# One bfloat16 token number, seven accumulation banks, a last tile in halves and an earlier routing schedule

**Profile.** One profiled execution on the slowest core, in us unless ns is written; L12 is line 12 of the kernel. 1 busy time (PEld: TensorE's weight loads), 2 busy tenths in 40 slices (PEclk: granted clock), 3 DMA queues, 4 the chain that ended last, 5 costly groups with the idle time before them and its releaser, 6 DMA issues.

```text
span 889.2 us, 10818 instructions
## 1 busy us (share of the span) xinstructions
PE 881.3 (99%) x3923; PEld 725.9 (82%) x3923; DVE 732.4 (82%) x1018; ACT 417.2 (47%) x645; POOL 519.6 (58%) x470
## 2 busy tenths in 40 slices
PE   8999999999999999999999999999999999999997
PEld 6888888888888888888888888888888888888886
DVE  6876855869898989898989898989898988889862
ACT  6865656644444434444444434343535353535350
POOL 2000007677777776767776767776777776772411
PEclk9999999999999999999999999999999999999999
DMA  8675549765858585848484858485757576764521
GB/s 279 193 265 194 195 149 303 243 220 192 279 170 271 170 267 163 276 151 284 142 292 138 291 146 287 154 276 166 263 171 260 183 246 189 240 199 169 170 91 47
DMA packets 72517, 186.40 MB, mean 210 GB/s; under 512 B 10384, under 2 KB 10640, under 8 KB 72464
## 3 DMA queue, kind: packets, MB, share of 16 engines
q1 hardware_dynamic: 44672, 101.79, 35.7%
q0 software_dynamic: 27648, 83.91, 27.5%
q10 hardware_dynamic: 144, 0.00, 0.0%
HBM read 152.11 MB, written 33.55 MB: 209 GB/s over the span
## 4 chain that ended last, share of the span: by engine, by line
PE 94%; DVE 2%; DMA 2%; ACT 1%; issue 1%; POOL 0%; SPq 0%; POOLq 0%; ACTq 0%
PE acc L847 31%; PE acc L849 31%; PE acc L848 31%; DMA raw<-w_value 1%; DMA wr_raw<-w_recept_t 1%; DMA gates<-wr_raw 1%; PE rt_bank L919 0%; DVE mix L701 0%; DVE xr_lo L711 0%; DVE hid L746 0%; ACT xr_hi L448 0%; DVE h_lo L750 0%; DVE wv_lo L717 0%; ACT wv_hi L470 0%; POOL out L390 0%
## 5 line engine op out<-in xcount | busy, mean ns | idle before, releaser
L383 POOL DMA_INDIRECT pair_even<-pairs,row_pair x128 | 141.3, 1104 | 164.2 <-DVE row_pair L675 125.5
L847 PE MATMUL acc<-xk_hi,wk_hi 128*128 128x512 f32 x512 | 199.5, 390 | 0.0
L847 PE MATMUL acc<-wv_hi,h_hi 128*128 128x512 f32 x512 | 199.3, 389 | 0.2 <-DVE h_lo L750 0.2
L482 ACT ACTIVATE hid<-acc 128x512 f32<-128x512 f32 x128 | 76.6, 599 | 261.8 <-PE acc L849 261.8
L849 PE MATMUL acc<-xk_hi,wk_lo 128*128 128x512 f32 x512 | 199.4, 389 | 0.0
L848 PE MATMUL acc<-wv_lo,h_hi 128*128 128x512 f32 x512 | 199.3, 389 | 0.0
L849 PE MATMUL acc<-wv_hi,h_lo 128*128 128x512 f32 x512 | 199.2, 389 | 0.0
L848 PE MATMUL acc<-xk_lo,wk_hi 128*128 128x512 f32 x512 | 199.2, 389 | 0.0
L383 POOL DMA_INDIRECT pair_odd<-pairs,row_pair x128 | 139.4, 1089 | 43.5 <-issue 38.7
L390 POOL DMA_INDIRECT out<-xrow,row_tok x64 | 85.6, 1337 | 113.3 <-DVE xrow L761 103.8
L746 DVE TENSOR_TENSOR hid<-hid 128x512 f32<-128x512 f32 x128 | 88.3, 690 | 50.8 <-ACT hid L482 49.1
(11 more groups left out here) (120 smaller groups left out, 1231.5 us busy)
## 6 DMA issues: line engine op xcount, KB each, us to landing
raw<-w_key SPq DMA_DIRECT2D x64, 512.0 KB, 4.7
raw<-w_value SPq DMA_DIRECT2D x64, 512.0 KB, 4.0
xT<-xs_t SPq DMA_DIRECT2D x13, 1026.0 KB, 7.7
gates<-gate SPq DMA_DIRECT2D x8, 1024.0 KB, 5.3
gates<-wr_raw SPq DMA_DIRECT2D x8, 1024.0 KB, 5.2
xT<-xs_t SPq DMA_DIRECT2D x11, 256.5 KB, 5.7
pair_even<-pairs,row_pair POOLq DMA_INDIRECT x128, 3.2
pair_odd<-pairs,row_pair POOLq DMA_INDIRECT x128, 3.0
```

The source lines that it names most:

```text
L383: pool.indirect_dma_start(pair[e % 2][:, i, :], None, pairs, bass.IndirectOffsetOnAxis(row_pair[:, a:a + 1], 0)).then_inc(s_pair[e % 2], 16)
L482: act.activation(hid[:, n % H_SLOTS, :], acc[n % 4][:, :], ACT.Relu).then_inc(s_relu, 1)
L847: pe.matmul(bank[:, :], hi, m_hi, start=first, stop=False)
```

**Starting point.**

| | before |
|---|---|
| median of 3 (us) | 890.96 (890.6 to 891.71) |
| the profiled execution (us) | 890.92 |
| its span (us) | 889.2 |
| TensorE busy | 881.3 us, 99% |
| VectorE (DVE) busy | 732.4 us, 82% |
| ScalarE (ACT) busy | 417.2 us, 47% |
| GpSimd (POOL) busy | 519.6 us, 58% |
| granted TensorE clock, mean | 0.998 |
| last two matmuls start at (us) | 883.16 and 883.39 |
| TensorE's own visible waits (us) | 1.3, 0.4, 0.3, 0.2, 0.2 |

**Computes.**

```python
xprev = jnp.concatenate([shift_state[:, None, :], x[:, :-1]], axis=1)
dxprev = xprev - x
xk = x + dxprev * time_maa_k
xr = x + dxprev * time_maa_r
e_idx = token_ids.reshape(N).astype(jnp.int32) * HASH_PRIME % E
pos = ...            # rank of the token among those of its expert
keep = pos < C
slot = jnp.where(keep, e_idx * C + pos, E * C)
buf = jnp.zeros((E * C + 1, D)).at[slot].set(xk.reshape(N, D))
h = jnp.square(jax.nn.relu(jnp.einsum('ecd,edf->ecf', buf[:E * C].reshape(E, C, D), w_key)))
y = pad(jnp.einsum('ecf,efd->ecd', h, w_value))[slot].reshape(B, T, D)
r = jax.nn.sigmoid(jnp.einsum('btd,ed->bte', xr, w_recept))
out = x + r * y
```

**Patch.** The number of a token in its group, which was carried as two bfloat16 numbers (lane and position) and put together again in float32, becomes the bit pattern of one bfloat16; `invert` then has half the columns and `spread` takes bfloat16. The accumulators rotate over 7 banks. The last `down` tile is computed in two halves of 256 columns in two banks, each with its own result and scatter. Routing steps stand in chunks 6 to 39 where they stood in 6 to 45, the first expert's gathers are issued one per chunk, and SyncE waits for the last scatters where GpSimd did.

```diff
-    PE_COUNT, PE_DROP, PE_INVERT, PE_SPREAD = 12, 22, 41, 44
-    DVE_ROUTE = (6, 8, 14, 16, 18, 19, 24, 25, 26, 28, 29, 30, 32, 33, 34, 36, 37, 42, 45)
+    PE_COUNT, PE_DROP, PE_INVERT, PE_SPREAD = 10, 17, 35, 38
+    GATHER_FIRST = 45
+    DVE_ROUTE = (6, 8, 11, 12, 13, 15, 18, 19, 20, 22, 24, 25, 27, 28, 30, 32, 36, 39)
...
-    SIG_AFTER = [g * KD + min(5 + g, 2 * KD - 1) for g in range(G)]
+    BANKS = 7
+    SIG_AFTER = [(KD + 1, KD + 2, KD + 3, KD + 3)] + [
+        tuple(g * KD + a for a in (KD + 2, KD + 2, KD + 3, KD + 3)) for g in range(1, G)]
+    TAIL = ((0, D // 2), (D // 2, D))
...
-            oh_aw = rt("oh_aw", [P, JG, 2, A, JB], BF16)
+            oh_aw = rt("oh_aw", [P, JG, A, JB], BF16)
...
-            select = rt("select", [P, Q, Q, BLOCK])
+            select = rt("select", [P, Q, Q, BLOCK], BF16)
...
+        def receptance_bank(g, t):
+            return acc[(g * ST + t) % BANKS]
+        def up_bank(e, m):
+            return acc[(G * ST + e * (KF + ST) + m) % BANKS]
+        def down_bank(e, t):
+            return up_bank(e, KF + t)
...
                 for i in range(SB):
+                    if e == 0:
+                        pool.wait_ge(s_mix, GATHER_FIRST + i)
...
-                step(dve.tensor_copy(tok_j[:, :], inv_ps[:, A:2 * A]))
-                dve.scalar_tensor_tensor(tok_f[:, :], inv_ps[:, 0:A], float(J), tok_j[:, :],
-                                         ALU.mult, ALU.add).then_inc(s_tok, 1)
+                step(dve.tensor_scalar(tok_i[:, :], inv_ps[:, :].bitcast(I32), TOKEN_SHIFT, None,
+                                       ALU.logical_shift_right))
+                dve.tensor_copy(tok_b[:, :], inv_ps[:, :]).then_inc(s_tok, 1)
...
+            def result_tail(part):
+                lo, hi = TAIL[part]
+                bank = down_bank(E - 1, t + part)
+                dve.wait_ge(s_D, n + 1 + part)
...
+                dve.scalar_tensor_tensor(gate[:, t, lo:hi], bank[:, 0:hi - lo], mask[:, n:n + 1],
+                                         gate[:, t, lo:hi], ALU.mult, ALU.mult).then_inc(s_y, 1)
...
+                dve.tensor_tensor(xrow[:, t, lo:hi], gate[:, t, lo:hi], xrow[:, t, lo:hi],
+                                  ALU.add).then_inc(s_res, 1)
...
-                    mm = pe.matmul(inv_ps[:, 0:2 * A], oh_b[:, jg, :, i],
-                                   oh_aw[:, jg, :, :, i].rearrange("p h a -> p (h a)"),
+                    mm = pe.matmul(inv_ps[:, :], oh_b[:, jg, :, i], oh_aw[:, jg, :, i],
...
-                                   select[:, b, :, :].rearrange("p q r -> p (q r)"), tok_f[:, :],
+                                   select[:, b, :, :].rearrange("p q r -> p (q r)"), tok_b[:, :],
...
+            def down_tail(part):
+                for k in range(KF):
+                    mm = triple(bank[:, 0:hi - lo], h_hi[:, k, rows], h_lo[:, k, rows],
+                                wv_hi[:, k, lo:hi], wv_lo[:, k, lo:hi], k == 0, k == KF - 1)
```

More of the change, by code:

```diff
@@ L69, in moe_token_shift @@
     NCH = KD + KF // FPC
-    N_CONST = 8
-    PE_COUNT, PE_DROP, PE_INVERT, PE_SPREAD = 12, 22, 41, 44
-    DVE_ROUTE = (6, 8, 14, 16, 18, 19, 24, 25, 26, 28, 29, 30, 32, 33, 34, 36, 37, 42, 45)
+    N_CONST = 7
+    EXP_BASE = 63
+    TOKEN_SHIFT = 23 - (J.bit_length() - 1)
+    TOKEN_BASE = EXP_BASE * J
+    PE_COUNT, PE_DROP, PE_INVERT, PE_SPREAD = 10, 17, 35, 38
+    GATHER_FIRST = 45
+    DVE_ROUTE = (6, 8, 11, 12, 13, 15, 18, 19, 20, 22, 24, 25, 27, 28, 30, 32, 36, 39)
     HALF = C // 2
     WARM = 8
-    SIG_AFTER = [g * KD + min(5 + g, 2 * KD - 1) for g in range(G)]
+    BANKS = 7
+    SIG_AFTER = [(KD + 1, KD + 2, KD + 3, KD + 3)] + [
+        tuple(g * KD + a for a in (KD + 2, KD + 2, KD + 3, KD + 3)) for g in range(1, G)]
     FIRST_XK = (60, 61, 62, 63)
     FIRST_KEY = (46, 49, 52, 55)
+    TAIL = ((0, D // 2), (D // 2, D))
     with ExitStack() as ctx:
@@ L147, in moe_token_shift @@
             index_b = rt("index_b", [P, P, JB], BF16)
-            index_j = rt("index_j", [P, J], BF16)
+            token_bits = rt("token_bits", [P, J], I32)
+            token_b = rt("token_b", [P, J], BF16)
             oh_b = rt("oh_b", [P, JG, P, JB], BF16)
             oh_a = rt("oh_a", [P, JG, A, JB], BF16)
-            oh_aw = rt("oh_aw", [P, JG, 2, A, JB], BF16)
+            oh_aw = rt("oh_aw", [P, JG, A, JB], BF16)
             b_b = rt("b_b", [P, J], BF16)
@@ L166, in moe_token_shift @@
             empty_excl = rt("empty_excl", [P, E])
-            lane = rt("lane", [P, 1])
             slot_pos = rt("slot_pos", [P, ST])
-            select = rt("select", [P, Q, Q, BLOCK])
+            select = rt("select", [P, Q, Q, BLOCK], BF16)
             lane_i = rt("lane_i", [P, 1], I32)
@@ L172, in moe_token_shift @@
             quarter = rt("quarter", [P, 1])
-            tok_j = rt("tok_j", [P, A])
-            tok_f = rt("tok_f", [P, A])
+            tok_b = rt("tok_b", [P, A], BF16)
+            tok_i = rt("tok_i", [P, A], I32)
+            pair_i = rt("pair_i", [P, Q * A], I32)
             zeros = rt("zeros", [P, P + C], BF16)
@@ L188, in moe_token_shift @@
         group_gate = [gate, wr_raw]
-        acc = [psum(f"acc{i}") for i in range(4)]
+        acc = [psum(f"acc{i}") for i in range(BANKS)]
         rt_bank = psum("rt_bank")
@@ L194, in moe_token_shift @@
         drop_ps = rt_bank[:, 2 * E:2 * E + 1]
-        inv_ps = rt_bank[:, P:P + 2 * A]
+        inv_ps = rt_bank[:, P:P + A]
         tok_ps = rt_bank[:, 2 * P:2 * P + Q * A]
+        def receptance_bank(g, t):
[4 more added lines that the diff above has]
+            return up_bank(e, KF + t)
         s_ids = sem("s_ids")
@@ L324, in _ @@
                 load_weight(n)
+            for t in range(ST - 1):
+                sp.wait_ge(s_scat[t], 16 * E)
+            sp.wait_ge(s_scat[ST - 1], 16 * (E - 1 + len(TAIL)))
         @block.gpsimd
@@ L352, in _ @@
             pool.memset(wide["ones_j"][:, :], 1.0).then_inc(s_const, 1)
-            pool.iota(lane[:, :], [[0, 1]], base=0, channel_multiplier=1,
-                      **small_ints).then_inc(s_const, 1)
             pool.iota(lane_i[:, :], [[0, 1]], base=0, channel_multiplier=1).then_inc(s_const, 1)
@@ L357, in _ @@
                       **small_ints).then_inc(s_const, 1)
-            pool.iota(index_j[:, :], [[1, J]], base=0, channel_multiplier=0,
-                      **small_ints).then_inc(s_const, 1)
+            pool.iota(token_bits[:, :], [[1, J]], base=TOKEN_BASE,
+                      channel_multiplier=J).then_inc(s_const, 1)
             pool.iota(index_b[:, :, :], [[1, P], [0, JB]], base=0, channel_multiplier=0,
@@ L391, in scatter, with scatter_tail @@
                                         xrow[:, t, :], None).then_inc(s_scat[t], 16)
+            def scatter_tail(part):
+                lo, hi = TAIL[part]
+                t = ST - 1
+                a = E * ST - 1
+                pool.wait_ge(s_res, E * ST + part)
+                pool.indirect_dma_start(out, bass.IndirectOffsetOnAxis(row_tok[:, a:a + 1], 0),
+                                        xrow[:, t, lo:hi], None,
+                                        element_offset=lo).then_inc(s_scat[t], 16)
             pool.wait_ge(s_rows, 1)
@@ L406, in _ @@
                 for t in range(ST):
+                    if e + 1 == E and t + 1 == ST:
+                        for part in range(len(TAIL)):
+                            scatter_tail(part)
+                        continue
                     scatter(e, t)
@@ L417, in _ @@
                     pool.drain()
-            for t in range(ST):
-                pool.wait_ge(s_scat[t], 16 * E)
         def weight_dst(n, key, value):
@@ L448, in split_xr, with sigmoid @@
                 act.copy(xr_hi[:, g % 2, k, :], mix[:, n % MIX_SLOTS, :]).then_inc(s_rhi, 1)
[L450 to L457, removed]
+            def sigmoid(g, t):
+                act.wait_ge(s_R, g * ST + t + 1)
+                if g == 1 and t == 0:
+                    act.wait_ge(s_wrlo, KD)
+                if g > 1:
+                    act.wait_ge(s_store[g % 2], 16 * (g // 2))
+                act.activation(group_gate[g % 2][:, t, :], receptance_bank(g, t)[:, :], ACT.Sigmoid).then_inc(s_sig, 1)
             def split_weight(n):
@@ L481, in relu @@
                     act.wait_ge(s_hlo, n - H_SLOTS + 1)
-                act.activation(hid[:, n % H_SLOTS, :], acc[n % 4][:, :], ACT.Relu).then_inc(s_relu, 1)
+                act.activation(hid[:, n % H_SLOTS, :], up_bank(*divmod(n, KF))[:, :], ACT.Relu).then_inc(s_relu, 1)
             def split_hidden(n):
@@ L517, in _ @@
                     split_xk(0, 1 + FIRST_XK.index(r))
-                if n in SIG_AFTER:
-                    sigmoids(SIG_AFTER.index(n))
+                g = r // KD
+                for t in range(ST):
+                    if n == SIG_AFTER[g][t]:
+                        sigmoid(g, t)
             for e in range(E):
@@ L645, in routing @@
                 yield
[L646 to L649, removed]
```

(85 more changed lines are left out.)

**Estimate beforehand.** TensorE, busy for 99% of the span, was taken to bound the kernel. The terms 0.3 + 0.2 + 0.7 + 0.55 + 0.2 - 0.2 = 1.75 us gave 889.2 us, range 887.7 to 890.8.

**Outcome.** Change in run time: +0.3%.

The change made the kernel slower: 893.56 us (median of 10, 891.12 to 895.07) where 890.77 us (median of 10) stood before. The ratio is 1.003, with a 95% interval of 1.002 to 1.004. The profiled execution took 892.61 us, with a span of 890.9 us and a mean granted clock of 0.997; TensorE is busy for 880.8 us of it, 0.5 us less than before, and the span is 1.7 us longer, so idle time has come in.

What follows compares the result with a forecast made beforehand.

Steps and rivals of the forecast that it cites:

- The earlier routing and the spaced gathers stay off TensorE's path, as DVE runs chunks ahead: Earlier, denser routing and gathers spaced over chunks: claimed not to hold up TensorE, because DVE works chunks ahead; no cost counted.
- TensorE is busy for 99%, so the time moves only by what is taken from its list, its waits or the end: Whole kernel: only TensorE's own list, its 2.4 us of visible waits, or the stretch behind its last matmul move the time.
- The strongest way to a slower time: Denser routing in chunks 11, 12, 13 ends DVE's lead; stalled chunk costs 2.7 us: 892 us; chance of slower 0.08.
- `invert`: 64 TensorE matmuls taking 3.8 us: half the columns save only 0.2 us, as bfloat16 weight loads take an estimated 0.055 us.
- `spread`: On TensorE, 8 passes taking 1.0 us become 4 bfloat16 passes of about 0.06 us each: 0.7 us saved.
- The end: Behind the last matmul: shorter passes at 256 columns save 0.55 us, and the smaller store may give 0.2 us.
- The halved tile: Last `down` tile on TensorE: 48 matmuls where 24 stood, with weight loads at 0.11 us, cost about 0.2 us.
- Seven banks: At the receptance matmuls' line: the one wait that a freer bank ends goes, 0.3 us saved.

**Why the prediction was wrong.**

Forecast were 889.2 us (887.7 to 890.8); 893.56 us were measured. The main cause of the measured outcome is one position in ScalarE's list. From group 2 on, the change moved the sigmoids of a group's first two tiles ahead of the split of a later chunk (the cast that makes the high part of its mixed input); in group 14 that chunk is the last, number 63, and DVE's mixing of the first expert's tokens stands behind it. With this order alone put into the kernel before, 895.88 us were measured beside 891.02; with it alone undone in the changed kernel, 887.98 us. So the order costs 4.9 us in the kernel before and 5.8 us in the changed one (2.8 us above the kernel before with it, 3.0 us below without it; the profiled executions of the changed kernel with it and without it are 5.0 us apart), and the rest of the change gives 3.0 us.

**"The earlier routing and the spaced gathers stay off TensorE's path, as DVE runs chunks ahead": the step that failed.** Routing and gathers did stay off it: with the order undone, TensorE's only wait for data behind the start is 1.2 us, for the hidden layer; and in the changed kernel the last of the first expert's gathers was issued by 158.8 us (158.3 before), long before the mixing began at 172.88. But the sum has nothing else for what the change moves on the other engines: it left out, without a reason, the new positions of the sigmoids, which the diff shows beside the seven banks, and they cost 4.9 to 5.8 us. DVE's lead was asked about; whether ScalarE's list could hold DVE up was not. In the trace ScalarE reached the sigmoids, waited 3.17 us for TensorE to finish the first tile of group 14, and kept the split of chunk 63 behind them, though DVE had mixed its input by 167.8 us: DVE then stood still for 3.84 us. The Trainium skill, "TensorE: Matmul & The Clock Gate", section "Architectural detail: the array is 16× 32×32, not 1× 128×128", says that the queues of ScalarE and VectorE are strictly first in, first out; this trace agrees, with the split at 171.63 us behind sigmoids that began at 170.45.

**"TensorE is busy for 99%, so the time moves only by what is taken from its list, its waits or the end": right, but it was read as if work that TensorE loses were time gained.** At the turn into phase two a second chain is just as long: the last group's sigmoids, the store of the gates (4.7 us), the first value split (the high part of the value weights), the hidden layer. In the changed kernel the late mixing stood ahead of it. Before, TensorE waited 0.2 us for it at the first `down` tile, so it had almost no slack, and TensorE's own gains could be kept only as far as this chain got shorter too. With the order undone TensorE got to that point 3.4 us sooner than before (its last matmul ahead of the wait started at 208.25 instead of 211.65 us), but went on only 2.33 us sooner (209.87 instead of 212.20). Most of the difference is in the store of the gates: it began 3.17 us sooner (183.67 instead of 186.84) but took 5.52 us instead of 4.71; why it took longer was not tried.

**The strongest way to a slower time was given as a DVE stalled by denser routing, with 892 us.** The time was on that side, but by another way. A second cost was in no sentence: in the changed kernel, after a wait of 2.6 us in the first `down` tile, the granted clock fell to half, and seven matmuls took 3.06 us instead of 1.72. When the gap was filled with ten matmuls whose result nobody reads, the clock stayed at 1.00 and the span was 1.4 us shorter with the data as late as it was.

**`invert`: 0.2 us forecast, 1.7 us measured (3.8 to 2.1 us).** I took the interval of two bfloat16 weight loads as half of the float32 interval of 0.11 us, 0.055 us, and so as the limit. The 64 loads took 1.99 us in all with 0.097 us for the last, so they followed each other at 0.030 us. The Trainium skill, "TensorE: Matmul & The Clock Gate", section "Back-to-back issue gap", has about 25 ns as the issue floor for matmuls of up to 64 columns, in a table of gaps between isolated matmuls; the trace, at 30 ns with a weight load for each, is near it. **`spread`: 0.7 us forecast, 0.7 measured.**

**The end: 0.75 us forecast, 1.35 measured.** From the start of the last matmul to DVE's start it is 0.31 us instead of 0.43, from there to the start of the store 1.23 instead of 1.75 (0.55 was forecast), and from the start of the store to the end 2.92 instead of 3.63. Which part of the last 0.71 us belongs to the half-sized store and which to the wait that moved from GpSimd to SyncE was not tried. **The halved tile: 0.2 us of cost forecast, 0.32 measured**, 48 matmuls at 0.12 us.

**Seven banks: 0.3 us forecast, 0.5 in the trace.** The wait for a freed bank stood between the first two groups, at 17.70 us, where two matmuls began 0.74 us apart instead of 0.23; it is gone from the trace after. No run had the seven banks alone. Together the terms that were forecast at 1.75 us came to 0.5 + 1.7 + 0.7 + 1.35 - 0.3 = 3.9 us in the traces, of which 3.0 us reached the time with the order undone; the wait in the first `down` tile, 1.2 us where it had been 0.2, is about as large as the rest.

**What to carry to other kernels.**

When a diff moves an operation that waits for another engine to an earlier place in an in-order list, ask what stands behind it in that list and which engine waits for that, above all at the last turn of a loop, where what comes next is the prologue of another phase. A busy share of 99% does not say that time taken from the busiest engine is gained: look at each turn between phases for a second chain with no slack (here a wait of 0.2 us in the trace before). Where the matmul engine would stand still for a few microseconds, the price can be more than the wait (here 1.34 us on top of 2.6 us).

**What the runs showed of the hardware that was not expected.**

- The granted clock stayed at 1.00 after TensorE stood still for 1.2 us (with the order undone) and for 1.4 us (at the first `up` tile of the changed kernel). It was at 0.50 after TensorE had stood still for 2.6 us (1.34 us lost), and fell too after 3.2 us, with the order put into the kernel before (about 1.6 us lost). With ten matmuls in the gap of the changed kernel it stayed at 1.00.
- Loads of 128x128 bfloat16 weights between matmuls of 64 columns followed each other at 0.030 us, between matmuls of 128 columns at 0.057 us ((3.67 - 0.097) / 63), though the record of one is 0.097 us long in both kernels. The length of the record is not the interval.
- Matmuls of 256 columns with float32 weights, which I had put at the 0.11 us of the loads, kept nearly the rate per column of those of 512: 0.12 us a matmul against 0.2267.
